# Spectral filters made in four 64x64 quadrants, two parts of making and then two pairs of products in turn

## The chip, the cores and the metric

One Trainium2 chip, 8 cores. Every core runs the same program on its own 4 of 32 samples and none waits for another. The metric is the device time of the slowest core, in microseconds. TensorE has two clock levels, 1.2 and 2.4 GHz; the profile gives the granted one as 0.5 and 1.0.

## The reference, cut to what matters

The model has six blocks; the last, a spectral transform unit (STU), is the one changed:

```
U_plus, U_minus = causal convolutions of u (and of u with alternating signs) with K=16 filters phi
out  = einsum('btkd,k,kde->bte', U_plus,  sigma**0.25, M_phi_plus)
out += einsum('btkd,k,kde->bte', U_minus, sigma**0.25, M_phi_minus)
out += sum_i shift(u, i) @ M_u[i]          # i = 0, 1, 2
```

It is done for four lengths (T, T/2, T/4, T/8) with four sets of matrices, weighted by one_hot(argmax) of four log weights. T is 1024, d and e run over 64 channels, all in float32.

## The kernel before

The causal convolution is done in the frequency domain, by blocks of 128 tokens (NBLK = 8 blocks), at NF = 128 frequencies of a transform of length 256. Frequencies go in NFG = 8 groups of FG = 16. `spectral_phase` calls three phases, each ended by all engines.

**`filter_phase`** makes three things. `psi` (the spectra of 35 filters and taps: real parts in partitions 0 to 63, imaginary parts in 64 to 127), by two 64-column matmuls for each block and a copy on ScalarE (line 2458). `spec` (the spectra of the tokens, for each frequency the pair real/imaginary and the pair turned by a quarter), by matmuls (line 2447) and three ScalarE copies each (lines 2465 to 2467). `mats` (the matrices of the chosen set, scaled), by VectorE from four pieces loaded by the SyncE queue (lines 2515, 2517). `mats` is block diagonal: VectorE first clears all of it (line 2477), makes the upper left block of 64x64 for every output channel e, and ScalarE copies it to the lower right (line 2472), at the very end of its list.

**`convolution_phase`** then makes, for every group g, the filters `filt` [128 partitions: real and imaginary parts over d; block, frequency, e], and multiplies them with `spec`.

- Making (`make`, line 2559): for each e one matmul of 128x128 weights `mats[:, e]` over the 128 columns of `psi[:, g]` (8 blocks x 16 frequencies). Half of the weights are zeros. Four e are a quad that fills a PSUM bank (3 banks in turn), 16 quads are a group. A quad is copied to `filt` by VectorE (even quads) or ScalarE (odd ones), 512 elements for each of 128 partitions (line 2603).
- Products (`multiply`, line 2573): for a pair of frequencies, 8 blocks x 2 frequencies of a matmul with 64-column weights, the even frequency to output partitions 0 to 63, the odd one to 64 to 127. A group has 8 pairs. Frequency 0 is special: its imaginary half is the highest frequency, with matrices of its own (`top`, lines 2549, 2580, 2607).
- Every float32 matmul stands as two records in the trace (a LDWEIGHTS and a MATMUL for each).
- Order on TensorE, written out by hand: `top`; the 16 quads of group 0; then for each g, quads 0 to 15 of group g+1, with a pair of products of group g behind each of the last eight. So nine quads stand in a row and then a quad and a pair take turns. A product waits until all of its group is copied, a copy until the group two before is multiplied, and ScalarE writes a finished group of products to `product` (line 2615).

**`synthesis_phase`** turns `product` back into tokens. Its loads start when the phase starts.

The last copies and the turn of work are in these lines:

```
for q in range(QUADS):
    make(0, q)
for g in range(NFG):
    for q in range(QUADS):
        if g + 1 < NFG:
            make(g + 1, q)
        if q >= QUADS - FG // 2:
            multiply(g, q - (QUADS - FG // 2))
```

Of the kernel before, what the change touches and what calls it, by code (L numbers as in the profile page):

```python
# [24 lines left out]
C = 64  # L25
# [2324 lines left out]
def filter_phase(nc, d, mats, psi, psi_top, active, spec):  # L2350
# [9 lines left out]
    with ExitStack() as ctx:  # L2360
# [29 lines left out]
        S = {n: sem(n) for n in "cleared empty quarter root top exp pieces doubled minus spectrum taken dft0 dft1 taken0 taken1".split()}  # L2390
# [60 lines left out]
        @block.scalar  # L2451
        def _(act):
            act.wait_ge(S["top"], 1)
            act.activation(st[:, 2], st[:, 1], ACT.Exp).then_inc(S["exp"], 1)
            for i in range(NBLK):
                act.wait_ge(S["spectrum"], i + 1)
                act.copy(psi_top[:, i:i + 1], spectra[i % 2][0:ROWS_F, NF:NF + 1])
                act.copy(psi[:, :, i, :], spectra[i % 2][:, 0:NF].rearrange("p (g f) -> p g f", f=FG)).then_inc(S["taken"], 1)
            for b in range(OWN):
                for h in range(2):  # L2460

                    act.wait_ge(S[f"dft{h}"], b + 1)
                    blocks = slice(h * (NBLK // 2), (h + 1) * (NBLK // 2))
                    both, turned = (spec[:, :, a, blocks, b].rearrange("p f n -> p n f") for a in range(2))
                    act.copy(both, out[b % 2][h].ap())
                    act.copy(turned[0:C], out[b % 2][h][C:P])
                    act.activation(turned[C:P], out[b % 2][h][0:C], ACT.Copy, scale=-1.0).then_inc(S[f"taken{h}"], 1)
            for piece in range(PIECES):

                act.wait_ge(S["pieces"], piece + 1)  # L2470
                e = slice(piece * EP, (piece + 1) * EP)
                act.copy(mats[C:P, e, C:P], mats[0:C, e, 0:C]).then_inc(S["doubled"], 1)

        @block.vector
        def _(dve):
            chain = Chain(dve, dve_chain)
            dve.memset(mats.ap(), 0.0).then_inc(S["empty"], 1)
# [29 lines left out]
            dve.wait_ge(S["empty"], 1)  # L2507
            for piece in range(PIECES):
                k = piece % 2
                dve.wait_ge(m_loaded[k], 16 * (piece // 2 + 1))  # L2510
                dst = mats[0:C, piece * EP:(piece + 1) * EP, 0:C]
                for i in range(SETS):
                    src = m_in[:, k, i, :].rearrange("p (e d) -> p e d", d=C)
                    if i == 0:
                        t = dve.tensor_scalar(dst, src, ws[0:C, 0:1], None, ALU.mult)
                    else:
                        t = dve.scalar_tensor_tensor(out=dst, in0=src, scalar=ws[0:C, i:i + 1], in1=dst, op0=ALU.mult, op1=ALU.add)
                    if i < SETS - 1:
                        chain.link(t)
                t.then_inc(S["pieces"], 1)  # L2520

def convolution_phase(nc, mats, psi, psi_top, spec, product):
# [4 lines left out]
    EQ = 4  # L2528
    QUADS = C // EQ
    BANKS = 3  # L2530
    with ExitStack() as ctx:
# [5 lines left out]
        made = [ctx.enter_context(nc.psum_tensor(f"g_made{k}", [P, EQ, NBLK, FG], F32)) for k in range(BANKS)]  # L2537
# [5 lines left out]
        S = {n: sem(n) for n in "made0 made1 taken0 taken1 top top_taken prod written".split()}  # L2543
# [3 lines left out]
        def _(pe):  # L2547
            for e in range(C):
                t = pe.matmul(top[:, e, :], mats[0:C, e, 0:C], psi_top.ap(), start=True, stop=True)
# [12 lines left out]
            def multiply(g, pair):  # L2562
                if pair == 0:
                    for k in range(2):
                        pe.wait_ge(S[f"taken{k}"], (g + 1) * QUADS // 2)
# [29 lines left out]
        def take(eng, copy, k):  # L2595
            for g in range(NFG):
                for q in range(k, QUADS, 2):
                    n = g * QUADS + q
# [6 lines left out]
                if k == 0 and g == 0:  # L2605
                    eng.wait_ge(S["top"], 1)
                    copy(filt_top.ap().rearrange("p i e -> p e i"), top.ap()).then_inc(S["top_taken"], 1)
                if k == 1 and g:
                    write(eng, copy, g - 1)
            if k == 1:  # L2610
# [126 lines left out]
def spectral_phase(nc, d):  # L2737

    with ExitStack() as ctx:
# [4 lines left out]
        mats = sb("mats", [P, C, P])  # L2744
        psi = sb("psi", [P, NFG, NBLK, FG])
# [8 lines left out]
def layouts(inputs):  # L2754
# [118 lines left out]
    out["stu_dft"] = np.stack([re, im_top], 1)  # L2873
    own = np.concatenate([re, -im, top[:, None]], 1)
# [49 lines left out]
```

## Time and profile before

| | us |
|---|---|
| median of 3 runs (1959.38, 1964.67, 2158.31) | 1964.67 |
| the profiled execution, its time | 1962.04 |
| its span (core 7, the slowest) | 1960.2 |
| spans of the 8 cores | 1950.3 to 1960.2 |
| TensorE busy in the span | 1735.3 (89%) |
| VectorE, ScalarE, GpSimd busy | 1170.2, 1081.4, 558.7 |
| granted TensorE clock, mean of core 7 | 0.927 |
| convolution phase of core 7, from the trace | 1722.03 to 1939.24 |

The span runs from the first instruction of the core to its last; the time of the execution is 1.8 us longer. Busy time of TensorE is the union of its matmul records, whose ends are modelled, so 89% is not 89% of what the array can do.

### The profile page before, as it was taken

The page shows a single profiled execution, that of the slowest core. Times are in us where ns is not written, and L with a number is a line of the kernel's source. Part 1 is how long each engine was busy: PE and PEld are TensorE (multiplying, and loading weights), DVE is VectorE, ACT ScalarE, POOL GpSimd, SP SyncE. Part 2 cuts the span into 40 slices and gives each one's busy share as a digit, 9 for nine tenths or more (in the row PEclk, how much of TensorE's full clock was granted, in tenths as well). Part 3 has the DMA queues.
Part 4 walks back from the last instruction along what each step waited for, and adds up shares of the span by engine and source line. Part 5 has one row for each costly group of instructions (what it writes and reads, how often), then busy time and mean ns, then how long its engine had stood idle before and what let it go on. Part 6 is the DMA issues. An engine that isn't in the chain of part 4 may idle for free. (4 is left out here: it accounts for less than half of the span.)

```text
span 1960.2 us, 41011 instructions; the slowest of 8 cores (1950.3 to 1960.2 us)
## 1 busy us (share of the span) xinstructions
PE 1735.3 (89%) x17578; PEld 1017.1 (52%) x17578; DVE 1170.2 (60%) x2354; ACT 1081.4 (55%) x1454; POOL 558.7 (29%) x429
## 2 busy tenths in 40 slices
PE   3999999999998399999999999987378997489998
PEld 1666676666665134333333333334214544489996
DVE  4677777777775367777777777741376642522332
ACT  1455555555554087778787878772104664533332
POOL 0044244344343333444444444430220101100000
PEclk9999999999999599999999999998658998578999
DMA  6322522423400101000000000000242300300002
GB/s 167 93 58 64 109 58 69 104 59 73 100 18 18 39 12 26 18 12 17 12 17 12 17 12 17 12 1 4 56 82 50 62 13 20 85 1 2 2 2 48
DMA packets 92173, 80.31 MB, mean 41 GB/s; under 512 B 71320, under 2 KB 74136, under 8 KB 90952
## 3 DMA queue, kind: packets, MB, share of 16 engines
q1 hardware_dynamic: 91988, 77.64, 17.4%
q8 instruction: 141, 2.31, 0.5%
q14 instruction: 44, 0.36, 0.1%
HBM read 61.79 MB, written 15.83 MB: 40 GB/s over the span
## 5 line engine op out<-in xcount | busy, mean ns | idle before, releaser
L1205 ACT ACTIVATE b_e<-b_scores,b_k 128x1024 f32<-128x1024 f32 x256 | 271.2, 1110 | 153.7 <-PE b_scores L1129 152.6
L1129 PE MATMUL b_scores<-b_qa,b_ka 64*128 64x512 f32 x1024 | 256.2, 619 | 2.3 <-DVE b_k L1271 2.3
L1214 ACT ACTIVATE b_e<-b_e 128x2048 f32<-128x2048 f32 x128 | 244.9, 1913 | 10.4
L1136 PE MATMUL b_attn<-b_e,b_xn 128*64 128x512 f32 x1024 | 247.9, 605 | 1.5 <-ACT b_e L1214 1.5
L2603 DVE COPY g_filt<-g_made 128x512 f32<-128x512 f32 x64 | 67.0, 1046 | 152.3 <-PE g_made L2559 152.3
L1002 POOL TENSOR_TENSOR b_st<-b_st,b_minus_half 128x8 f32<-128x8 f32 x64 | 105.0, 1641 | 179.8 <-DVE b_st L1239 179.8
L1136 PEld LDWEIGHTS b_attn<-b_e,b_xn 128*64 128x64 f32 x1024 | 62.1, 136 | 171.9 <-issue 127.9
L1129 PEld LDWEIGHTS b_scores<-b_qa,b_ka 64*128 64x128 f32 x1024 | 88.6, 187 | 110.1 <-issue 101.0
L2603 ACT COPY g_filt<-g_made 128x512 f32<-128x512 f32 x64 | 67.1, 1048 | 138.9 <-PE g_made L2559 138.9
L2559 PE MATMUL g_made<-w_psi,w_mats 128*128 128x128 f32 x1024 | 135.1, 289 | 0.0
L2210 DVE TENSOR_REDUCE c_top<-c_rows 128x1 f32<-128x512 f32 (+3 forms) x192 | 102.2, 555 | 52.4 <-PE c_rows L1880 33.5
L2103 ACT ACTIVATE c_p<-c_keys 128x512 f32<-128x512 f32 (+3 forms) x192 | 90.0, 492 | 73.2 <-PE c_keys L1899 46.9
L2559 PEld LDWEIGHTS g_made<-w_psi,w_mats 128*128 128x128 f32 x1024 | 124.0, 199 | 1.2
L244 POOL TENSOR_TENSOR a_st<-a_st,a_minus_half 128x2 f32<-128x2 f32 x32 | 22.4, 701 | 322.0 <-DVE a_st L754 246.8
L304 PE MATMUL a_ps<-a_image,a_mixed_w 128*64 128x512 f32 x384 | 92.3, 614 | 1.2 <-DVE a_sm L687 1.2
L1006 POOL TENSOR_TENSOR b_qk<-b_qk 128x1024 f32<-128x1024 f32 x32 | 60.5, 1892 | 114.8 <-DVE b_qk L1259 114.8
L997 POOL TENSOR_TENSOR b_sqr<-b_cen 128x512 f32<-128x512 f32 x64 | 66.5, 1040 | 92.2 <-DVE b_cen L1233 92.2
L1877 PE MATMUL c_rows<-c_ks,c_qs 96*128 96x512 bf16 (+3 forms) x192 | 75.6, 398 | 12.4 <-DMA c_ks<-bounce_scratch 5.8
L2705 POOL COPY i_staged<-w_product 128x512 f32<-128x512 f32 x4 | 4.0, 1047 | 262.2 <-POOLq L85 262.2
L1246 DVE TENSOR_TENSOR b_xn<-b_cen,b_st 128x512 f32<-128x512 f32 (+1 forms) x64 | 67.0, 1047 | 17.4 <-POOL b_st L1002 17.4
L573 ACT COPY a_ft<-a_ps 64x512 f32<-64x512 f32 x64 | 37.1, 580 | 72.0 <-PE a_ps L382 71.2
L1896 PE MATMUL c_keys<-c_qs,c_ks 99*128 99x512 bf16 (+3 forms) x192 | 66.1, 355 | 10.9 <-DMA c_ks<-bounce_scratch 5.9
(356 smaller groups left out, 3563.5 us busy)
## 6 DMA issues: line engine op xcount, KB each, us to landing
a_image<-xp_dram SPq DMA_DIRECT2D x64, 289.0 KB, 8.2
a_xs<-xc_dram SPq DMA_DIRECT2D x16, 512.0 KB, 6.5
a_xr<-x_dram SPq DMA_DIRECT2D x32, 256.0 KB, 9.5
x_scratch<-a_x SPq DMA_DIRECT2D x32, 256.0 KB, 2.9
b_x2in<-x_scratch SPq DMA_DIRECT2D x32, 256.0 KB, 2.6
bounce_scratch<-c_parts SPq DMA_DIRECT2D x8, 384.0 KB, 4.4
c_qs<-bounce_scratch SPq DMA_DIRECT2D x24, 128.0 KB, 5.1
f_m_in<-stu_m_dram SPq DMA_DIRECT2D x4, 560.0 KB
```

Source lines behind the costliest of these rows:

```text
L304: pe.matmul(ps1[yp * C:(yp + 1) * C, s, 0:512], mixed_w[:, e, s * COLUMNS + t * C:s * COLUMNS + (t + 1) * C], image[:, 2 * e + s, yp:yp + ...
L1002: pool.tensor_tensor(st[k][:, 2], st[k][:, 3], minus_half.ap(), ALU.pow).then_inc(S[f"rstd{k}"], 1)
L1129: t = pe.matmul(scores[:, kb % 2, h * HT:(h + 1) * HT], ka[rows, m % 2, kb * P:(kb + 1) * P], qa[rows, m % 2, :], start=True, stop=True)
L1136: t = pe.matmul(attn[h * C:(h + 1) * C, m % 2, :], xn[:, m % 3, token_block(kb), :], e2[:, kb % 4, h * HT:(h + 1) * HT], start=(kb == 0), ...
L1205: act.activation(e1[:, kb % 4], scores[:, kb % 2], ACT.Exp, bias=k2[:, m % 2, kb * 32:kb * 32 + 1]).then_inc(S["e1"], 1)
L1214: act.activation(e2[:, pair], e1[:, pair], ACT.Exp).then_inc(S["e2"], 2)
L1246: dve.tensor_tensor(out, cen[k][:, :, from_channel:C], per_tile(st[k][:, 2], C - from_channel), ALU.mult)\
L1877: t = pe.matmul(rows_ps[:, n % 2, 0:hi - lo], qs[0:R, slot, h, qb * P:(qb + 1) * P], ks[0:R, slot, h, lo:hi], start=True, stop=not diagonal)
L2103: act.activation(p[:, (g % 2) * H + h, 0:hi - lo], keys_ps[:, n % 2, 0:hi - lo], ACT.Exp).then_inc(S["e"], 1)
L2210: dve.tensor_reduce(top[:, lo // 512, h * KB + qb:h * KB + qb + 1], rows_ps[:, n % 2, 0:hi - lo], X, ALU.max, negate=True)\
L2559: t = pe.matmul(made[n % BANKS][:, x], mats[:, q * EQ + x, :], psi[:, g], start=True, stop=True)
L2603: copy(filt[g % 2][:, :, :, q * EQ:(q + 1) * EQ].rearrange("p i f x -> p x (i f)"), made[n % BANKS].ap().rearrange("p x i f -> p x (i f)") ...
```

## The change

- `mats` loses its zeros: it is [128, 64, 64], the same 64x64 matrices in both halves of the partitions. VectorE's clearing of it (line 2477) and the wait for that go. ScalarE's copy at the end of `filter_phase` stays, with packed output.
- `psi` is stored with even and odd frequencies of a group apart (8 each). The odd frequencies have real and imaginary halves exchanged, in the constants `stu_basis` and `stu_dft`, so in `psi` and `spec` alike.
- `make` works on parts of 8 e (8 parts in a group, 2 sets of banks). For each e there are four matmuls of 64x64 weights over 64 columns: both halves of the partitions, for even and odd frequencies. Even ones go straight, odd ones to the other half of the output, so each of the four uses another quadrant of the array. Two of them, of different input halves, write the same bank in different partitions.
- After each part VectorE copies the bank of the even frequencies and ScalarE that of the odd ones, 512 elements each, with a step of two frequencies in `filt`.
- The order on TensorE: two parts of group g+1, then two pairs of products of group g, four times a group; ahead of it all 8 parts of group 0.

```diff
-                act.copy(psi[:, :, i, :], spectra[i % 2][:, 0:NF].rearrange("p (g f) -> p g f", f=FG)).then_inc(S["taken"], 1)
+                act.copy(psi[:, :, :, i, :], spectra[i % 2][:, 0:NF].rearrange("p (g f r) -> p g r f", f=FG // 2, r=2)).then_inc(S["taken"], 1)
...
-                act.copy(mats[C:P, e, C:P], mats[0:C, e, 0:C]).then_inc(S["doubled"], 1)
+                act.copy(mats[C:P, e], mats[0:C, e]).then_inc(S["doubled"], 1)
...
-            dve.memset(mats.ap(), 0.0).then_inc(S["empty"], 1)
...
-            dve.wait_ge(S["empty"], 1)
...
-                dst = mats[0:C, piece * EP:(piece + 1) * EP, 0:C]
+                dst = mats[0:C, piece * EP:(piece + 1) * EP]
...
-    EQ = 4
-    QUADS = C // EQ
-    BANKS = 3
+    EQ = 8
+    PARTS = C // EQ
+    BANKS = 2
...
-        made = [ctx.enter_context(nc.psum_tensor(f"g_made{k}", [P, EQ, NBLK, FG], F32)) for k in range(BANKS)]
+        made = [[ctx.enter_context(nc.psum_tensor(f"g_made{k}{par}", [P, EQ, NBLK, FG // 2], F32)) for par in range(2)] for k in range(BANKS)]
...
-                    before = n - BANKS
-                    pe.wait_ge(S[f"taken{before % 2}"], before // 2 + 1)
+                    for par in range(2):
+                        pe.wait_ge(S[f"taken{par}"], n - BANKS + 1)
                 for x in range(EQ):
-                    t = pe.matmul(made[n % BANKS][:, x], mats[:, q * EQ + x, :], psi[:, g], start=True, stop=True)
-                t.then_inc(S[f"made{n % 2}"], 1)
+                    for par in range(2):
+                        for part in range(2):
+                            rows, to = slice(part * C, (part + 1) * C), (part + par) % 2 * C
+                            t = pe.matmul(made[n % BANKS][par][to:to + C, x], mats[rows, q * EQ + x, :], psi[rows, g, par],
+                                          start=True, stop=True)
+                t.then_inc(S["made"], 1)
...
-            for q in range(QUADS):
+            for q in range(PARTS):
                 make(0, q)
             for g in range(NFG):
-                for q in range(QUADS):
+                for q in range(0, PARTS, 2):
                     if g + 1 < NFG:
                         make(g + 1, q)
-                    if q >= QUADS - FG // 2:
-                        multiply(g, q - (QUADS - FG // 2))
+                        make(g + 1, q + 1)
+                    multiply(g, q)
+                    multiply(g, q + 1)
...
-                for q in range(k, QUADS, 2):
-                    n = g * QUADS + q
-                    eng.wait_ge(S[f"made{k}"], n // 2 + 1)
-                    if q == k and g >= 2:
+                for q in range(PARTS):
+                    n = g * PARTS + q
+                    eng.wait_ge(S["made"], n + 1)
+                    if q == 0 and g >= 2:
 
                         eng.wait_ge(S["prod"], g - 1)
-                    copy(filt[g % 2][:, :, :, q * EQ:(q + 1) * EQ].rearrange("p i f x -> p x (i f)"),
-                         made[n % BANKS].ap().rearrange("p x i f -> p x (i f)")).then_inc(S[f"taken{k}"], 1)
+                    copy(filt[g % 2][:, :, par:FG:2, q * EQ:(q + 1) * EQ].rearrange("p i f x -> p x i f"),
+                         made[n % BANKS][par].ap()).then_inc(S[f"taken{par}"], 1)
...
-        mats = sb("mats", [P, C, P])
-        psi = sb("psi", [P, NFG, NBLK, FG])
+        mats = sb("mats", [P, C, C])
+        psi = sb("psi", [P, NFG, 2, NBLK, FG // 2])
...
-    out["stu_dft"] = np.stack([re, im_top], 1)
-    own = np.concatenate([re, -im, top[:, None]], 1)
+    odd = freq % 2 == 1
+    out["stu_dft"] = np.stack([np.where(odd, -im, re), np.where(odd, re, im_top)], 1)
+    own = np.concatenate([re, np.where(odd, im, -im), top[:, None]], 1)
```

## Rows read from the trace of the kernel before

**Rows 1.** Stretches of the convolution phase: length, busy time (records) by engine, clock, DMA.

```profile
1722.03:1735.78 13.75, 13.72 (x129) 13.72 (x129) 0.00 (x0) 0.00 (x0) 0.00 (x0) 0.50 0.01 1
1735.78:1761.21 25.43, 25.43 (x201) 25.31 (x200) 13.24 (x13) 12.29 (x12) 0.00 (x0) 0.88 0.00 1
1761.21:1765.06 3.85, 3.85 (x50) 3.27 (x49) 1.02 (x1) 0.25 (x1) 0.00 (x0) 1.00 0.02 4
1765.06:1785.98 20.92, 20.92 (x283) 19.51 (x281) 3.14 (x3) 4.11 (x4) 0.00 (x0) 0.67 0.01 2
1785.98:1810.11 24.13, 24.13 (x388) 23.00 (x385) 8.38 (x8) 8.97 (x10) 0.00 (x0) 1.00 0.01 2
1810.11:1930.89 120.78, 120.74 (x1924) 115.01 (x1920) 41.92 (x40) 44.99 (x46) 0.00 (x0) 1.00 0.01 2
1930.89:1939.24 8.35, 7.64 (x256) 7.58 (x256) 0.00 (x0) 1.17 (x2) 0.00 (x0) 1.00 0.02 4
```

**Rows 2.** Groups of instructions in the convolution phase: busy us, mean ns, idle before, releaser.

```profile
L2559 PE MATMUL g_made<-w_psi,w_mats 128*128 128x128 f32 x1024 | 135.1, 289 | 0.0
L2603 ACT COPY g_filt<-g_made 128x512 f32<-128x512 f32 x64 | 67.1, 1048 | 138.9 <-PE g_made L2559 138.9
L2603 DVE COPY g_filt<-g_made 128x512 f32<-128x512 f32 x64 | 67.0, 1046 | 152.3 <-PE g_made L2559 152.3
L2615 ACT COPY w_product<-g_prod 128x512 f32<-128x512 f32 x8 | 4.7, 587 | 7.3 <-PE g_prod L2573 7.2
```

**Rows 3.** Timeline of one group's turn on TensorE: start, us, what, count.

```profile
1785.98 8.12 PEld L2559 LDWEIGHTS g_made<-w_psi,w_mats 128*128 128x128 f32 x72
1794.21 1.01 PEld L2573 LDWEIGHTS g_prod<-w_spec,g_filt 128*64 128x64 f32 x32
1795.25 0.97 PEld L2559 LDWEIGHTS g_made<-w_psi,w_mats 128*128 128x128 f32 x8
1796.34 1.01 PEld L2573 LDWEIGHTS g_prod<-w_spec,g_filt 128*64 128x64 f32 x32
1796.44 1.08 ACT L2603 COPY g_filt<-g_made 128x512 f32<-128x512 f32 x1 [1.97 <-PE g_made L2559]
```

**Rows 4.** Timeline, products of the last group alone.

```profile
1930.94 7.58 PEld L2573 LDWEIGHTS g_prod<-w_spec,g_filt 128*64 128x64 f32 x256 [0.19 <-issue]
```

**Rows 5.** Timeline, a convolution of the first block in four quadrants: matmuls, first weight loads.

```profile
47.97 2.85 PE L314 MATMUL a_ps<-a_image,a_mixed_w 64*64 64x512 f32 x24
47.97 0.21 PEld L314 LDWEIGHTS a_ps<-a_image,a_mixed_w 64*64 64x64 f32 x8 [0.82 <-issue]
```

**Rows 6.** A stretch of line 1119 alone: two diagonal quadrants that write one bank.

```profile
739.60:740.61 1.01, 1.01 (x4) 0.19 (x4) 1.00 0.26 58
```

**Rows 7.** A stretch of line 1911 alone (four column tiles, 64 columns each).

```profile
1646.00:1646.22 0.22, 0.22 (x24) 0.22 (x16) 1.00 0.00 0
```

**Rows 8.** Queue, kind, packets, MB, share of 16 engines, from 1736 to 1939 us.

```profile
q8 instruction: 24, 0.39, 0.8%
```

**Rows 9.** Timeline at the 1.2 GHz clock: a pair of products, a quad.

```profile
1766.41 1.79 PEld L2573 LDWEIGHTS g_prod<-w_spec,g_filt 128*64 128x64 f32 x32 [0.22 <-issue]
1768.22 1.78 PEld L2559 LDWEIGHTS g_made<-w_psi,w_mats 128*128 128x128 f32 x8
1770.23 1.79 PEld L2573 LDWEIGHTS g_prod<-w_spec,g_filt 128*64 128x64 f32 x32 [0.22 <-issue]
```

**Rows 10.** Timeline of the filter phase and the start of the next.

```profile
1670.38 6.88 DVE L2477 MEMSET w_mats<- 128x8192 f32 x1 [8.47 <-issue]
1675.64 2.11 POOL L2419 TENSOR_TENSOR f_one<-f_sigma,f_quarter 128x1 f32<-128x1 f32 x1
1685.98 0.15 ACT L2457 COPY w_psi_top<-f_spectra 64x1 f32<-64x1 f32 x1 [0.96 <-PE f_spectra L2437]
1690.33 6.45 PE L2447 MATMUL f_out<-f_dft,f_u 128*64 128x128 f32 x80 [3.11 <-DMA f_u<-u_scratch]
1704.89 3.90 DVE L2517 SCALAR_TENSOR_TENSOR w_mats<-f_m_in,f_ws,w_mats 64x1024 f32<-64x1024 f32 x3
1717.32 3.87 ACT L2472 COPY w_mats<-w_mats 64x1024 f32<-64x1024 f32 x4
```

More of the change, by code:

```diff
@@ L2389, in filter_phase @@
         dft_loaded = sem("dft_loaded")
-        S = {n: sem(n) for n in "cleared empty quarter root top exp pieces doubled minus spectrum taken dft0 dft1 taken0 taken1".split()}
+        S = {n: sem(n) for n in "cleared quarter root top exp pieces doubled minus spectrum taken dft0 dft1 taken0 taken1".split()}
         loads = [(alt.ap(), "stu_alt"), (sigma.ap(), "stu_sigma"), (logits.ap(), "stu_logits"),
@@ L2542, in convolution_phase @@
         filt_top = ctx.enter_context(nc.sbuf_tensor("g_filt_top", [C, NBLK, C], F32))
-        S = {n: sem(n) for n in "made0 made1 taken0 taken1 top top_taken prod written".split()}
+        S = {n: sem(n) for n in "made taken0 taken1 top top_taken prod written".split()}
         block = ctx.enter_context(nc.Block())
@@ L2548, in _ @@
             for e in range(C):
-                t = pe.matmul(top[:, e, :], mats[0:C, e, 0:C], psi_top.ap(), start=True, stop=True)
+                t = pe.matmul(top[:, e, :], mats[0:C, e, :], psi_top.ap(), start=True, stop=True)
             t.then_inc(S["top"], 1)
             def make(g, q):
-                n = g * QUADS + q
+                n = g * PARTS + q
                 if n >= BANKS:
-                    before = n - BANKS
-                    pe.wait_ge(S[f"taken{before % 2}"], before // 2 + 1)
+                    for par in range(2):
+                        pe.wait_ge(S[f"taken{par}"], n - BANKS + 1)
                 for x in range(EQ):
-                    t = pe.matmul(made[n % BANKS][:, x], mats[:, q * EQ + x, :], psi[:, g], start=True, stop=True)
-                t.then_inc(S[f"made{n % 2}"], 1)
+                    for par in range(2):
[4 more added lines that the diff above has]
+                t.then_inc(S["made"], 1)
             def multiply(g, pair):
@@ L2564, in multiply @@
                     for k in range(2):
-                        pe.wait_ge(S[f"taken{k}"], (g + 1) * QUADS // 2)
+                        pe.wait_ge(S[f"taken{k}"], (g + 1) * PARTS)
                     if g >= 2:
@@ L2584, in multiply, with take @@
                     t.then_inc(S["prod"], 1)
-            for q in range(QUADS):
+            for q in range(PARTS):
                 make(0, q)
             for g in range(NFG):
-                for q in range(QUADS):
+                for q in range(0, PARTS, 2):
                     if g + 1 < NFG:
                         make(g + 1, q)
-                    if q >= QUADS - FG // 2:
-                        multiply(g, q - (QUADS - FG // 2))
-        def take(eng, copy, k):
+                        make(g + 1, q + 1)
+                    multiply(g, q)
+                    multiply(g, q + 1)
+        def take(eng, copy, par):
             for g in range(NFG):
-                for q in range(k, QUADS, 2):
-                    n = g * QUADS + q
-                    eng.wait_ge(S[f"made{k}"], n // 2 + 1)
-                    if q == k and g >= 2:
+                for q in range(PARTS):
+                    n = g * PARTS + q
+                    eng.wait_ge(S["made"], n + 1)
+                    if q == 0 and g >= 2:
                         eng.wait_ge(S["prod"], g - 1)
-                    copy(filt[g % 2][:, :, :, q * EQ:(q + 1) * EQ].rearrange("p i f x -> p x (i f)"),
-                         made[n % BANKS].ap().rearrange("p x i f -> p x (i f)")).then_inc(S[f"taken{k}"], 1)
-                if k == 0 and g == 0:
+                    copy(filt[g % 2][:, :, par:FG:2, q * EQ:(q + 1) * EQ].rearrange("p i f x -> p x i f"),
+                         made[n % BANKS][par].ap()).then_inc(S[f"taken{par}"], 1)
+                if par == 0 and g == 0:
                     eng.wait_ge(S["top"], 1)
                     copy(filt_top.ap().rearrange("p i e -> p e i"), top.ap()).then_inc(S["top_taken"], 1)
-                if k == 1 and g:
+                if par == 1 and g:
                     write(eng, copy, g - 1)
-            if k == 1:
+            if par == 1:
                 write(eng, copy, NFG - 1)
```

## The prediction

> **What bounds the kernel now.** The page first: TensorE is busy 89% of the span, the others 60% and less. The page's chain only follows the last phase back to its loads, so I cut the changed stretch. The table of stretches [rows 1] shows 217 us from the first `top` matmul to the last copied product, in which TensorE is busy for all but about 1 us. In the groups of that stretch [rows 2] the matmuls of making have no idle time before them, while the copies of VectorE and ScalarE are 67 us each and stood idle for 139 and 152 us, released by TensorE. So TensorE sets the time here, copies have room, and what is taken from TensorE comes off the end, as each core runs alone and the next phase starts when this one stops.
>
> Next, what one group costs TensorE. In the timeline [rows 3] 72 weight loads of making (9 quads) take 8.12 us: 0.113 us a record. A pair of products is 32 records; the last group, products alone [rows 4], has 256 in 7.58 us: 0.0296 a record, 0.947 a pair. A quad and a pair in turn take 1796.34 - 1794.21 = 2.13 us, though 8 x 0.113 + 0.947 = 1.85: the two changes of shape cost 0.28 us. A full group is 24.13 us, and five more are 120.78, or 24.16 each [rows 1].
>
> **The change, part by part.** Each sum is against the profiled execution (1962.04 us, its span 1960.2 and 1.8 around it); the median of the runs is 2.6 above it.
>
> 1. *The rate of a quadrant.* Not in the trace for these matmuls, so from its neighbours. Products are two column tiles at a time; each has 64 columns of weights and at most 64 moving ones, and a record every 0.0296 us is one every 0.059 for each tile. A quadrant has the same 64 columns of weights and 64 moving, so I take 0.059 per tile, and four tiles at once if the array allows: 0.0148 a record. Three rows bear on "if". The image convolution [rows 5] puts 24 records of 512 columns in four quadrants into 2.85 us, 0.119 each, where single matmuls of 512 columns at the making's rate (128 columns in 0.113) would take 0.45: nearly four at once, and eight weight loads fall in 0.21 us. Line 1911 starts 16 loads in 0.22 us [rows 7], 0.014 each, so TensorE can be fed at that pace, at least for a moment. Line 1119 [rows 6] writes one bank from two diagonal quadrants, as the change does: four records of 512 columns in 1.01 us, which is 0.25 each, two at a time. The ends: 0.014 [rows 7] and 0.059 (one at a time). I take 0.0148, since rows 5 is nearest in shape.
>
> On that last point a page speaks against the change. The Trainium skill, "TensorEngine Tiling (Array Packing)", section Restrictions and Gotchas, says that different row tiles cannot access the same PSUM bank simultaneously. If the chip kept them apart here, two quadrants would run at a time, and the sum would be that of the second rival; line 1119's row contradicts it where the partitions differ.
>
> 2. *Making.* An e is 4 matmuls, 8 records: 8 x 0.0148 = 0.118 us, against 2 x 0.113 = 0.226. A part of 8 e is 64 records, 0.947 us; the same as a pair of products.
>
> 3. *Groups 1 to 6.* Eight parts 7.58, eight pairs 7.58, four turns instead of eight at 0.28 each 1.12: 16.28 us instead of 24.12. Six times 7.84 is **47.1 us**. Changes between 64x64 and 128x64 are not in a row here; I take the same 0.28, ends 0 and 0.56, so 6.7 us either way over six groups.
>
> 4. *The copies.* There are still 128 of 512 elements, 64 for each engine, at 1.05 us. Per group that is 8.4 us, 9.0 with ScalarE's write of 0.59 [rows 2], below 16.28. In the steady turn a part's bank is needed again 4 us after it was filled. The step in `filt` doubles; packed copies of that size are 0.587, these 1.05, and I bound the new one by another such factor, 1.87. Even then it is 15 us a group, still under. Taken: 1.05. PSUM sets: a part waits for both engines and the copies of two parts before. After two parts in a row come two pairs (1.9 us), which cover both copies. ScalarE's write waits for the last pair with its eight copies already done; the next copy is due a part later (0.95 us), more than 0.59.
>
> 5. *The start, without cover.* Ten parts now stand in a row ahead of the first product (before: 25 quads, 25.43 us [rows 1]). Here the copies decide: with two sets, two parts take one making, one copy and two hand-overs (a copy starts 0.1 us after the next matmul [rows 3]): 0.95 + 1.05 + 0.3 = 2.3, so 1.15 a part. The clock stands at 1.2 GHz first: a mean of 0.88 over 25.43 us is 6.1 us at half. There a part costs what 64 records at half the pair's pace do: 32 product records are 1.79 us [rows 9], so 64 in four tiles are 1.79 too, 3.4 parts in 6.1 us. The rest: 6.6 x 1.15 = 7.6. Sum 13.7, **11.7 us** saved. With copies of 1.87 it is 5 us less.
>
> 6. *The rest of group 0.* Before: 7 turns of 2.13 would be 14.9 us; the row has 20.92 at a mean clock of 0.67 [rows 1], so low clock costs 6.1. The first pair with its `top` matmuls (3.85 us) is the same code. After: 7 pairs, 6 parts and 3 turns are 6.6 + 5.7 + 0.8 = 13.1; I leave the 6.1 in: 19.2, **1.7 us** saved. The ends: all of the 6.1 gone, or as much again lost.
>
> 7. *`top`, the last group, the last phase*: unchanged (13.75, 8.35 us).
>
> 8. *The filter phase.* The clearing of 6.88 us goes. VectorE then starts when the constants are there, at the latest at 1675.64 when GpSimd uses them, instead of 1677.26; TensorE's spectra come up to 1.6 us earlier. That is hidden: the token spectra wait 3.11 us for the load of `u`, and from there ScalarE's list is full until its copies of `mats` end at 1721.2 [rows 10]. The SyncE queue isn't touched. If VectorE's clearing also slowed GpSimd's, ahead of those loads, up to 2 us come back; taken 0. VectorE ends the pieces at 1708.8, ScalarE reaches them at 1717.3: 8.5 us of cover. The copies of `mats` have packed output now and are on the path; 1024 elements in 0.97 us are no slower per element than a packed 512 in 0.587, so 0. The `psi` copies read every other element; they have 0.96 us of idle time before each, so 0, and without that cover at most 8 x 0.3.
>
> Sum: 47.1 + 11.7 + 1.7 = 60.5. 1962.04 - 60.5 = **1902 us**.
>
> **The rivals.**
>
> *A. TensorE is not fed fast enough.* For: the change makes 4096 records of making from 1024, and nothing in the trace runs below 0.0296 a record for more than a moment; rows 7 is 16 records. Between the ends 0.0148 and 0.0296 I take 0.022: a part 1.41, a group 20.0 (saves 24.9), the start 3 + 14.1 = 17.1 (saves 8.3), the rest of group 0 22.0 (loses 1.1). **1930 us**.
>
> The Trainium skill has a rule of this sort, "TensorE: Matmul & The Clock Gate", Part 1: matmuls never start closer than about 25 ns, however few columns. By that figure the sum would be 20 us saved, an estimate of 1942; the 16 loads in 0.22 us [rows 7] speak against it where tiles differ.
>
> *B. Two quadrants at a time*, as the shared bank or the common columns would force. For: all steady rows with small matmuls are two at a time. Against: rows 5 and 6. Then 0.0296 a record, a part 1.89, a group 23.85 (saves 1.6 in six), the start 21.9 (saves 3.5), the rest of group 0 24.9 (loses 4.0): **1961 us**, no change.
>
> *C. Slower: the clock falls.* In the steady turn of before it is 1.00 for 145 us, but after the pair with 64x64 `top` matmuls it stood low for most of 20.92 us [rows 1], and in the changed kernel 64x64 matmuls are half of the work. All at 1.2 GHz: a part and a pair 1.79 each, a change of shape 0.3, a group 29.8 (loses 34), the start 17.9 (saves 7.5), the rest of group 0 24.2 (loses 3.3), the last group 14.3 (loses 6.6): **1999 us**. It is slower than before once some 60% of the phase is at the low level. Against: rows 5 is 64x64 work at full pace, and products alone ran at 1.00 [rows 1].
>
> *D. One quadrant at a time*: 0.059 a record, 3.78 a part: 89 us lost in six groups and 30 in the rest, **2081 us**. Only if the exchange of halves makes each matmul wait for its predecessor; rows 5 says no.
>
> **How the numbers follow.** Forecast 0.73, A 0.08, B 0.09, C 0.05, D 0.05. Faster by over 2% (under about 1925; 2% is about what a measurement of this kernel can tell from no change): the forecast and a quarter of A, 0.75. Within 2%: the rest of A, B, and the half of C that is nearer, 0.17. Slower: D and half of C, 0.08. The forecast's own range: 1889 (low clock of group 0 gone, 2 us in the filter phase, turns 5 us cheaper) to 1920 (slow copies 5, turns 7, clock 6). The range of 8 in 10 adds A up to 0.026 a record: 1889 to 1945.
>
> **What would show it.** A steady group near 16.3 us between two of ScalarE's product writes; 64 loads of making in about 0.95 us; the first product some 13.7 us after the first making, with copies back to back in between; TensorE still without idle time in the turns. A: gaps released by issue. B: 1.9 us a part. C: clock of 0.5 after the start. Wrong altogether: TensorE idle in the steady turn, released by `g_filt` copies.

## The result, and the profile after

The kernel of after takes 1941.2 and 1944.7 us in its undisturbed runs, beside 1964.7 us for the median of before: a ratio of 0.989 (0.986 to 0.992). That is 1% faster and lies within the 2% that count as no change; forecast were 1902 us, 3% faster. (The median over all four runs, 2028 us, holds two in which one die ran at a lower clock; those are left out throughout.) The traced run is one of the two, 1944.69 us with a span of 1942.9. The direction held. Of a saving of 60.5 us, 17 came. The time lies at the very end of the range that was given 8 chances in 10 (1889 to 1945), and what lies above 1920 was in it for rival A alone. In the mean of the eight cores the span fell by 21.6 us (1955.9 to 1934.3); the slowest core of after is one of four that ran the last group at the low clock (step 7 below).

The stretches of the convolution phase on the slowest core, as in [rows 1]: length, then busy time (records) of PE, PEld, DVE, ACT, POOL, then the clock, DMA share and GB/s. The first is the start, the second the rest of group 0 with its first pair, the third groups 1 to 6, the fourth the last group.

```profile
1734.08:1752.05 17.97, 13.71 (x645) 12.65 (x644) 12.28 (x10) 11.72 (x9) 0.00 (x0) 0.88 0.02 4
1752.05:1774.50 22.45, 20.58 (x664) 19.42 (x665) 8.97 (x7) 9.02 (x8) 0.00 (x0) 0.85 0.02 4
1774.50:1907.50 133.00, 108.00 (x4612) 101.75 (x4614) 61.84 (x48) 65.60 (x55) 0.00 (x0) 0.97 0.02 5
1907.50:1921.10 13.60, 13.60 (x256) 13.50 (x254) 0.00 (x0) 0.57 (x1) 0.00 (x0) 0.50 0.01 2
```

Against the forecast: six groups 133.0 instead of 97.7 (**+35.3**), the start 17.97 instead of 13.7 (**+4.3**), the rest of group 0 22.45 instead of 23.05 (3.85 and 19.2; -0.6), the last group 13.6 instead of 8.35 (**+5.3**). `top` starts 1.4 us earlier and is 0.3 shorter, and the last phase is 0.8 longer. The sum is +43.4; 1942.9 is 43.2 above the forecast span of 1899.7.

The third row is where the gain stayed: TensorE, which had no idle time in this stretch before [rows 1], stands still for 25 of 133 us. The timeline of weight loads in two turns of it (start, us, what, count, idle time before and its releaser) shows how:

```profile
1779.74 0.43 PEld L2560 LDWEIGHTS g_made<-w_psi,w_mats 64*64 64x64 f32 x23
1780.88 1.65 PEld L2560 LDWEIGHTS g_made<-w_psi,w_mats 64*64 64x64 f32 x105 [0.70 <-issue]
1782.59 0.77 PEld L2575 LDWEIGHTS g_prod<-w_spec,g_filt 128*64 128x64 f32 x23
1784.72 1.30 PEld L2575 LDWEIGHTS g_prod<-w_spec,g_filt 128*64 128x64 f32 x41 [1.36 <-issue]
...
1790.00 1.95 PEld L2575 LDWEIGHTS g_prod<-w_spec,g_filt 128*64 128x64 f32 x64
1791.97 1.96 PEld L2560 LDWEIGHTS g_made<-w_psi,w_mats 64*64 64x64 f32 x128
1794.00 0.71 PEld L2575 LDWEIGHTS g_prod<-w_spec,g_filt 128*64 128x64 f32 x21
1795.81 1.36 PEld L2575 LDWEIGHTS g_prod<-w_spec,g_filt 128*64 128x64 f32 x43 [1.10 <-issue]
1797.19 1.36 PEld L2560 LDWEIGHTS g_made<-w_psi,w_mats 64*64 64x64 f32 x84
1799.43 0.78 PEld L2560 LDWEIGHTS g_made<-w_psi,w_mats 64*64 64x64 f32 x44 [0.88 <-issue]
```

Two things are to be seen. Undisturbed, the turn is as forecast: 128 records of making in 1.96 us, 0.0153 each (step 1 took 0.0148), two pairs in 1.95, and from one pair of pairs to the next 1794.00 - 1790.00 = 4.0 us; four such turns are 16.0 us a group (step 3 took 16.28). And the stops don't care where in a turn they fall, in the middle of a part or of a pair: between one and the next lie 105 + 23 = 128 records, and 43 + 84 = 127. A record is a weight load and a matmul, so that is 256 instructions. The waits of TensorE from 1774 to 1907 us (us in total, times, longest):

```profile
PEld g_made L2560 <- issue: 14.8, 21, 1.6
PEld g_prod L2575 <- issue: 14.2, 12, 1.7
```

33 stops, 29.0 us, and none of weight for a copy. Between each stop and the next lie 127 or 128 records, three times 255, where one was passed over. 96.0 for the turns, 29.0 and at most 4.3 (8.5 us of the 133 at 1.2 GHz) make 129.3; 3.7 us I can't assign. The instruction queue in the same stretch (packets, MB, share):

```profile
q8 instruction: 37, 0.61, 1.8%
```

37 packets in 133 us, one every 3.6 us; before it was 18 in 144.9 us, one in 8.1. Each is 16 KB. Read one by one, the packets and the stops mesh: the packets that start at 1778.19, 1782.07, 1793.26 and 1796.83 are there at 1779.40, 1783.40, 1794.30 and 1797.98, and TensorE goes on at 1780.88, 1784.72, 1795.81 and 1799.43, always 1.3 to 1.5 us later. The next packet starts 1.0 to 1.7 us after that. So the cycle is about 1.1 of transfer, 1.4 until it is used and 1.1 until the next is asked for, and in the mean of these 37 it allows 256 instructions in 3.6 us: 0.014 us each, 0.028 a record. A turn has 128 records of making and 64 of products, 1.5 cycles or 5.4 us for what takes TensorE 4.0. Four turns are 21.6 us a group.

The copies (busy us, mean ns, idle before and releaser):

```profile
L2606 ACT COPY g_filt<-g_made 128x512 f32<-128x512 f32 x64 | 82.8, 1362 | 89.0 <-PE g_made L2560 88.9
L2606 DVE COPY g_filt<-g_made 128x512 f32<-128x512 f32 x64 | 82.3, 1333 | 115.8 <-PE g_made L2560 115.7
```

They are 1.33 and 1.36 us instead of 1.05 [rows 2], and still idle for longer than they work.

### The profile page after: what moved, and what is told of

It is laid out like the page before. It is cut to its first block and busy times, and to the rows that moved or that the text cites. A ratio compares the mean times of both kernels' runs of the same rounds, so it can differ in the third digit from the quotient of the medians.

```text
span 1942.9 us, 47216 instructions; the slowest of 8 cores (1927.7 to 1942.9 us)
## 1 busy us (share of the span) xinstructions
PE 1689.2 (87%) x20650; PEld 971.3 (50%) x20650; DVE 1179.0 (61%) x2353; ACT 1095.4 (56%) x1454; POOL 557.1 (29%) x429
## 5 line engine op out<-in xcount | busy, mean ns | idle before, releaser
L1214 ACT ACTIVATE b_e<-b_e 128x2048 f32<-128x2048 f32 x128 | 244.6, 1911 | 10.4
L2606 DVE COPY g_filt<-g_made 128x512 f32<-128x512 f32 x64 | 82.3, 1333 | 115.8 <-PE g_made L2560 115.7
L2606 ACT COPY g_filt<-g_made 128x512 f32<-128x512 f32 x64 | 82.8, 1362 | 89.0 <-PE g_made L2560 88.9
L2560 PE MATMUL g_made<-w_psi,w_mats 64*64 64x64 f32 x4096 | 81.2, 232 | 16.8 <-issue 14.9
L2575 PE MATMUL g_prod<-w_spec,g_filt 128*64 128x32 f32 (+7 forms) x2048 | 77.2, 231 | 14.3 <-issue 14.3
L2560 PEld LDWEIGHTS g_made<-w_psi,w_mats 64*64 64x64 f32 x4096 | 73.3, 144 | 21.4 <-issue 18.2
L2575 PEld LDWEIGHTS g_prod<-w_spec,g_filt 128*64 128x64 f32 x2048 | 72.5, 152 | 17.9 <-issue 15.7
```

What stands on the lines that cost most here:

```text
L1214: act.activation(e2[:, pair], e1[:, pair], ACT.Exp).then_inc(S["e2"], 2)
L2560: t = pe.matmul(made[n % BANKS][par][to:to + C, x], mats[rows, q * EQ + x, :], psi[rows, g, par], start=True, stop=True)
L2575: t = pe.matmul(prod[g % 2][rows, pair, 0:parts, i * OWN:], filt[g % 2][:, i, f], spec[:, g * FG + f, 0:parts, 0:NBLK - i].rearrange("p a ...
L2606: copy(filt[g % 2][:, :, par:FG:2, q * EQ:(q + 1) * EQ].rearrange("p i f x -> p x i f"), made[n % BANKS][par].ap()).then_inc(S[f"taken{par ...
```

## The experiments

The theories, as the expectations name them: **F**, the fetch of instructions holds TensorE, so that the count of its instructions sets the time. Its rivals, which the expectations call **T** where they are taken together, put the time in the matmuls themselves (mixed quadrants), in their order (changes of shape, the runs of parts), or in the copies (their wider step, or the two engines at once). "Instructions" are those of TensorE: a record is two. Times of single runs stand beside 1962 to 1965 us for before on the same chip.

**More instructions, no more matmuls.** In after, and as a control in before, nine waits ahead of each `e` (each `x` of `make`) that are long satisfied:

```diff
                 for x in range(EQ):
+                    for _ in range(9):
+                        pe.wait_ge(S["top"], 1)
```

After: 

> The changed kernel with nine more waits ahead of the eight records of each e, all on a semaphore that has long been reached; they make four instructions of TensorE for each e, 256 a group, besides the 1545 that a group has. Theory F (instructions don't arrive fast enough: every 256 instructions of TensorE need about 3.6 us to be fetched): 1801 instructions are 7.0 packets, a group takes 25.3 us instead of 21.7, and the phase about 28 us more. Rival T (the stalls come from the quadrants, the changes of shape or the copies): a satisfied wait costs next to nothing, a group stays at 21.7 us (up to 22.5 if each wait instruction costs 3 ns).

Before: 

> The kernel before with the same nine waits ahead of each e: 1029 instead of 773 instructions a group. Theory F: 4.0 packets at 3.6 us are 14.5 us, below the 24.1 of its group, so the group stays at 24.1 to 24.4. If the added wait instructions cost time themselves (60 ns each), a group grows by 15 us here as in the changed kernel.

And one wait, which rides on a matmul, in after: 

> The changed kernel with one more wait ahead of each e, which rides on the first matmul and makes no instruction of its own. Theory F: a group stays at 21.7 us. If a wait on a matmul itself stops the run of loads (rival to what the run with nine waits shows), a group grows by 64 times some 50 ns, 3 us.

Measured: 2109.9, 2076.4 and 1948.5 us. A group of after takes 42.6 us, with the whole phase at a clock of 0.50; a group of before takes 37.5 instead of 24.13, at 1.00. Eight packets more in the whole run (173 against 165, and 149 against 141) say how many instructions the waits became: 2048, or 256 a group. The control decides what the pair is worth: before has room for them, with a packet every 8 us and no stops, and it still lost 13.4 us a group, 52 ns for each. Such a wait costs time of its own, and in after the clock stayed low as well. So the pair can't tell F from its rivals; it was the wrong tool. Six groups of each, after with the waits first:

```profile
1816.70:2072.10 255.40, 249.41 (x4612) 206.17 (x4614) 62.93 (x48) 66.63 (x55) 0.00 (x0) 0.50 0.01 3
1820.70:2045.40 224.70, 216.03 (x2304) 162.75 (x2304) 49.80 (x48) 53.30 (x55) 0.00 (x0) 1.00 0.01 2
```

The timeline of the control's weight loads shows the work broken up between waits:

```profile
1787.30 0.30 PEld L2561 LDWEIGHTS g_made<-w_psi,w_mats 128*128 128x128 f32 x2 [0.25 <-issue]
1787.81 1.18 PEld L2561 LDWEIGHTS g_made<-w_psi,w_mats 128*128 128x128 f32 x6 [0.21 <-issue]
```

The single wait left the groups at 22.3 us, within their scatter (20.9 to 24.3).

**The order.** One part and one pair in turn in after (twice as many changes of shape, the same instructions):

```diff
-                for q in range(0, PARTS, 2):
+                for q in range(PARTS):
                     if g + 1 < NFG:
                         make(g + 1, q)
-                        make(g + 1, q + 1)
                     multiply(g, q)
-                    multiply(g, q + 1)
```

> The changed kernel with one part and one pair in turn, so eight turns a group instead of four. Theory F: TensorE waits for instructions anyway, the same 1545 instructions a group take 21.7 us as before, within 0.5, and the added changes of shape (4 times 0.28 us) vanish in shorter stalls. Rival T (TensorE itself is the bound): 22.8 us or more a group, 7 us more over the phase.

Measured: 1945.1 us, and the same stops in the timeline, 127 or 128 records apart. Six groups on the slowest core, in the table of stretches, and their two largest waits of weight loads:

```profile
1778.70:1914.10 135.40, 111.25 (x4599) 102.58 (x4588) 63.63 (x49) 66.40 (x56) 0.00 (x0) 1.00 0.02 4
PEld g_made L2560 <- issue: 19.2, 23, 1.3
PEld g_prod L2575 <- issue: 9.1, 12, 1.1
```

TensorE's own work, at 17.1 us a group, is not the bound. But the added changes of shape did not quite vanish in shorter stops, as F had it: the groups take 21.4 to 23.6 us, 22.5 in the mean of all cores, where after has 21.8 (and 22.2 to 22.3 in the three runs that change nothing in the order), and F allowed 0.5 more. The packets come every 3.75 us instead of 3.6, so the cycle is not a fixed time, and what lengthens it was not tried. That the total is the same is in part chance: the clock stood at 1.00 here, in the last group too (7.9 us).

Then the order alone, in before: four quads, then two pairs, with the matmuls of before:

```diff
-                for q in range(QUADS):
+                for q in range(0, QUADS, 4):
                     if g + 1 < NFG:
-                        make(g + 1, q)
-                    if q >= QUADS - FG // 2:
-                        multiply(g, q - (QUADS - FG // 2))
+                        for k in range(4):
+                            make(g + 1, q + k)
+                    multiply(g, q // 2)
+                    multiply(g, q // 2 + 1)
```

> The kernel before with only the order changed: four quads of 128x128 making, then two pairs of products, four times a group, nothing in quadrants. By the rows of before, four turns fewer at 0.28 us: a group 23.0 instead of 24.13 us, 7 to 8 us less over the phase, ratio 0.996. It has 773 instructions a group, so theory F sees no stall. If the order were the whole of the measured gain of the change, the ratio would be 0.989.

Measured: 1951.4 us, 0.993 (0.991 to 0.995). A turn of it, in the timeline of weight loads:

```profile
1786.09 1.95 PEld L2573 LDWEIGHTS g_prod<-w_spec,g_filt 128*64 128x64 f32 x64
1788.06 3.65 PEld L2559 LDWEIGHTS g_made<-w_psi,w_mats 128*128 128x128 f32 x32
1791.83 1.95 PEld L2573 LDWEIGHTS g_prod<-w_spec,g_filt 128*64 128x64 f32 x64
```

And its six groups, in the table of stretches:

```profile
1782.40:1920.10 137.70, 137.70 (x2310) 134.33 (x2312) 49.99 (x48) 54.32 (x54) 0.00 (x0) 1.00 0.01 2
```

22.95 us a group in every core, no idle time, clock 1.00. So of the 24.13 - 22.17 = 1.96 us that a group of after's slowest core saves, the order gives 1.2 by itself, without quadrants. The change, priced at 7.84 us a group for both together, is worth 0.8 more than that. The two don't simply add up: where instructions are the limit, as in after, the order has little left to give (the run above). In the whole time, the order alone gives 14 us (7 to 8 were expected) of the 20 or so that after gains. Besides 7 from the groups, some 5 come from the start, as 20 quads stand ahead of the first product instead of 25 (19.60 us instead of 25.43).

**The copies.** A packed step in `filt` (256 bytes between elements instead of 512):

```diff
-        filt = [... [P, NBLK, FG, C], F32)) for k in range(2)]
+        filt = [... [P, NBLK, 2, FG // 2, C], F32)) for k in range(2)]
```

> The changed kernel with even and odd frequencies kept apart in the filters too, so that a copy writes with the step of the kernel before (256 bytes instead of 512). If the doubled step is what made a copy 1.34 us instead of 1.05, copies fall to 1.05 and the start, where copies set the pace, gets 2 to 3 us shorter. If two engines copying at the same moment is the cause, copies stay at 1.34. In a steady group theory F sees no change either way: 21.7 us.

Measured: 1944.2 us, and the copies are still 1.34 and 1.35 us in the median. The step is not what makes them slow. Next, ScalarE waits for VectorE's copy of the same part, so that the two don't run together:

```diff
                     eng.wait_ge(S["made"], n + 1)
+                    if par:
+                        eng.wait_ge(S["taken0"], n + 1)
```

> The changed kernel with ScalarE's copy of each part waiting for VectorE's of the same part, so the two never copy at the same moment. If two copies at one moment slow each other, a copy falls from 1.34 to about 1.05 us on each engine; if their shape (innermost run of 8) costs it, it stays. The steady group stays at 21.8 by theory F, since 4.3 us of copies fit a turn of 5.4 us; the start, where copies have no cover, gets up to 5 us longer.

Measured: 1944.6 us. The groups of instructions:

```profile
L2608 DVE COPY g_filt<-g_made 128x512 f32<-128x512 f32 x64 | 65.3, 1043 | 137.1 <-PE g_made L2560 136.9
L2608 ACT COPY g_filt<-g_made 128x512 f32<-128x512 f32 x64 | 65.1, 1038 | 114.8 <-DVE g_filt L2608 114.6 <-issue 0.2
```

Alone, each copy is back at 1.04 us: it is their running at the same time that costs 0.3. In before the two engines took quads in turn. And the time hardly moves whether a copy takes 1.04 or 1.36 or starts 1.04 late, so copies are not the limit of the steady turn. Six groups, 22.1 us each:

```profile
1779.90:1912.60 132.70, 108.63 (x4609) 102.69 (x4608) 48.68 (x48) 51.98 (x55) 0.00 (x0) 0.96 0.02 5
```

**Fewer instructions.** Two groups are made at once: each matmul of making moves 128 columns (the frequencies of one parity of two groups, in eight blocks) instead of 64, so there are 2048 of them instead of 4096, for the same products and the same number and size of copies to `filt`. The filters then stand in four sets instead of two, and the products are written over the token spectra that are used up. The core of the edit:

```diff
-    EQ = 8
+    EQ = 4
-        made = [[... [P, EQ, NBLK, FG // 2], F32)) for par in range(2)] for k in range(BANKS)]
+        made = [[... [P, EQ, NBLK, FG], F32)) for par in range(2)] for k in range(BANKS)]
-                for q in range(0, PARTS, 2):
-                    if g + 1 < NFG:
-                        make(g + 1, q)
-                        make(g + 1, q + 1)
+                for q in range(0, FG // 2, 2):
+                    if g // 2 + 1 < NFG // 2:
+                        make(g // 2 + 1, g % 2 * (PARTS // 2) + q)
+                        make(g // 2 + 1, g % 2 * (PARTS // 2) + q + 1)
```

> Quadrants with twice the moving columns: the filters of two groups are made at once (128 moving columns), parts of four e, four sets of filters in place of two; the products are unchanged and are written over the token spectra that are used up. 2048 records of making instead of 4096, so 1030 instructions a group, 4.0 packets. Theory F: fetching allows 14.5 us a group, the array then decides: making 7.2 (records of 128 columns, four at once, 0.028 each), products 7.6, turns 1.1, so about 16 us a group instead of 21.7; the start is longer (18 parts at 1.1 to 1.4 us, 25 us instead of 18). The phase is 25 to 35 us shorter than that of the changed kernel, the time about 1910, ratio to before 0.97. Rival T (four quadrants don't keep up for long, or the shared bank holds them): 20 us a group or more and a time above 1935.

Measured: 1896.4 us, 0.965 (0.963 to 0.966). A turn of it, in the timeline of weight loads:

```profile
1786.85 1.95 PEld L2575 LDWEIGHTS g_prod<-w_spec,g_filt 128*64 128x64 f32 x64 [0.17 <-issue]
1788.82 1.74 PEld L2560 LDWEIGHTS g_made<-w_psi,w_mats 64*64 64x64 f32 x64
1790.73 1.95 PEld L2575 LDWEIGHTS g_prod<-w_spec,g_filt 128*64 128x64 f32 x64 [0.17 <-issue]
```

Five of its groups, in the table of stretches:

```profile
1781.20:1858.70 77.50, 77.50 (x2566) 73.67 (x2567) 50.85 (x40) 53.88 (x45) 0.00 (x0) 1.00 0.02 4
```

The instruction packets of that stretch:

```profile
q8 instruction: 20, 0.33, 1.8%
```

15.5 us a group in all cores, TensorE without idle time, and a packet every 3.88 us, just above the 3.6 that after gets in the mean. Making is only 11% cheaper here on TensorE than in after (1.74 us instead of 1.96 for the same elements, 0.9 us in four turns), and the group is 6.7 us shorter. 4.8 of them are the stops (29.0 in six groups), 0.5 the shorter turn (3.88 for 4.0 us), at most 0.7 the low clock; the rest stays open. The whole gained more than was expected (1910 us), as no core has a slow last group either. But the edit changes more than the count, so one more pair:

**Products left out.** In after, and in the version with two groups, `multiply` does only the first of its eight blocks `i` (the other seven are not computed), 32 records of products a group instead of 256:

```diff
-                for i in range(NBLK):
+                for i in range(1):
```

After: 

> The changed kernel with seven of eight blocks of every product left out (the output is not the reference's): 4 records of products a pair instead of 32, the making and its copies as they are. A group is 1024 instructions of making, 64 of products and 9 waits, 1097, or 4.3 packets. Theory F (a packet of 256 instructions needs about 3.6 us): 15.4 us a group, with stalls in the makings. Rival T (nothing but the array, the shapes and the copies binds): 8 parts at the 1.34 us of their copies, 11 us a group.

Two groups: 

> The same blocks of the products left out of the kernel that makes two groups at once (the output is not the reference's). The same 8 copies by each engine a group, the same quadrants and turns, but 512 + 64 + 9 = 585 instructions a group, 2.3 packets. Both theories: the copies bind, 8 x 1.34 = 10.8, so about 11 us a group; theory F puts it 4 us below the kernel with 64 columns, rival T puts both at the same 11 us.

Measured: 1893.7 and 1857.6 us. After with few products, in the timeline of weight loads:

```profile
1787.23 1.49 PEld L2560 LDWEIGHTS g_made<-w_psi,w_mats 64*64 64x64 f32 x94 [1.28 <-issue]
1788.78 0.31 PEld L2575 LDWEIGHTS g_prod<-w_spec,g_filt 128*64 128x64 f32 x8
1789.44 0.48 PEld L2560 LDWEIGHTS g_made<-w_psi,w_mats 64*64 64x64 f32 x25 [0.34 <-DVE g_filt L2606]
1791.05 1.60 PEld L2560 LDWEIGHTS g_made<-w_psi,w_mats 64*64 64x64 f32 x103 [1.13 <-issue]
```

Its six groups, in the table of stretches:

```profile
1769.70:1868.70 99.00, 67.11 (x3224) 58.97 (x3216) 61.41 (x49) 64.04 (x55) 0.00 (x0) 1.00 0.02 4
```

Their instruction packets:

```profile
q8 instruction: 25, 0.41, 1.8%
```

16.5 us a group, with a third of TensorE's time idle, at a clock of 1.00. 544 records a group are 4.25 packets: 3.9 us each, where F had expected 3.6 and 15.4 a group. Some of that is waits for copies, which come on top here (the second line):

```profile
PEld g_made L2560 <- issue: 28.7, 24, 1.5
PEld g_made L2560 <- DVE g_filt L2606: 5.4, 20, 0.4
PEld g_prod L2575 <- issue: 2.7, 2, 1.4
```

From one stop by issue to the next lie 94 + 8 + 25 = 127 records again, although seven eighths of the products, and their time, are gone. The version with two groups has 288 records and 11.2 us a group, the eight copies' 10.8 and little else (its packets: 11 in 55.9 us). Five of its groups:

```profile
1774.60:1830.50 55.90, 51.80 (x1423) 41.66 (x1412) 50.59 (x41) 51.93 (x47) 0.00 (x0) 1.00 0.01 3
```

Work on TensorE, changes of shape, copies and waits are the same or nearly so in the two; the count of the making's instructions is what differs, and with it 5.3 us. The first version's stops by issue are 31.4 us in six groups, or 5.2 each. With the copies' own time as its floor, the second can't say how short the first would be without stops, only that 11.2 us is possible where 16.5 were taken. The pair speaks for F, and against a cost that lies in the products or in the changes to them.

**The best of them.** With the stops gone, the version with two groups has its start left: 25.2 us until the first product, copies back to back at 1.34 us. There the 64 `top` matmuls (13.5 us at 1.2 GHz, ahead of all making) can run between parts, while TensorE waits for copies:

```diff
-            for e in range(C):
-                t = pe.matmul(top[:, e, :], mats[0:C, e, :], psi_top.ap(), start=True, stop=True)
-            t.then_inc(S["top"], 1)
+            def tops(q):
+                for e in range(4 * q, 4 * q + 4):
+                    t = pe.matmul(top[:, e, :], mats[0:C, e, :], psi_top.ap(), start=True, stop=True)
+                if q == PARTS - 1:
+                    t.then_inc(S["top"], 1)
             ...
             for q in range(PARTS):
                 make(0, q)
+                tops(q)
```

> The kernel that makes two groups at once, with the 64 matmuls for the highest frequency no longer ahead of the making but four behind each of the first 16 parts, where TensorE waits for the copies (1.34 us a part against 0.9 of making). The 13.5 us that they take alone, at 1.2 GHz, are hidden: by the copies' pace the start stays at 25 to 27 us. Time 1883 to 1887 against 1896, ratio to before 0.958. If the low clock lasts longer for it, as the making then starts after an idle stretch, up to 4 us of this are lost.

Measured: 1889.6 us, 0.961 (0.957 to 0.965), its lowest run 1887.5: a few us more than expected. On its slowest core the start is

```profile
1726.81:1753.94 27.13, 26.64 (x704) 26.15 (x704) 22.53 (x18) 22.58 (x17) 0.00 (x0) 0.89 0.01 3
```

27.1 us with `top` in it, where the version above takes 13.5 and 25.2 one after the other: 11.5 us fewer in the phase, of which the runs show 7 at the end. This core came into the phase at 1726.8 us, the slowest one of the version above at 1723.0, and these 3.8 us are most of the rest; the eight cores of this run start it between 1712.1 and 1726.9 us.

## Why the prediction was wrong, and where it was right

- **Step 1, the rate of a quadrant: right.** 0.0153 us a record over 128 records (0.0148 forecast), four at once, both row halves into one bank. So rivals B and D fall. By the rule of the Trainium skill, "TensorEngine Tiling (Array Packing)", Restrictions and Gotchas, that different row tiles can't access the same bank at the same time, it should have been two at a time; the trace doesn't agree for halves that write different partitions.
- **Step 2** follows: a part 0.98 us (0.947).
- **Step 3: the one that failed, by 35.3 of 43.4 us.** Its sum is right for TensorE's own work (16.0 a group by the undisturbed turn, 16.28 forecast) and wrong as a time, since it took for granted that instructions come as fast as they are used. That was rival A, and the prediction had its row. The failed argument stands there: 16 KB packets, some 125 records each, 1.08 us each, "so one fetch at a time allows 0.0087 a record". The first two are right. The third is how long a packet is on its way, and not how long it takes from one packet to the next; the trace of before could not show that, since it asked for one only every 8 us. The cycle is 3.6 us in the mean, so the bound is 0.028 a record, twice what the quadrants need and near the slow end of what rival A allowed (0.0296). Rival A, priced between 0.0148 and 0.0296 at 0.022 for making alone, came to 20.0 a group and 1930 us. It left out that products go through the same queue: 768 records at 0.028 are 21.6 us, and 22.17 were measured. Sixteen loads [rows 7] show the pace of the array, and not that of the supply, as rival A itself said.
- The Trainium skill's figure of 25 ns ("TensorE: Matmul & The Clock Gate", Part 1) gave an estimate of 1942 us, and 1941 and 1945 came. That is chance: no such floor is in the trace, where 128 weight loads with their matmuls stand 15.3 ns apart. The mean of 28 ns is made of these and of the stops.
- **Step 4, the copies: the term wrong, the conclusion right.** 1.33 and 1.36 us instead of 1.05, within the bound of 1.87, but for another reason than the step in `filt`: the two engines now copy at the same time, and when they don't it is 1.04. 64 of them a phase and 0.3 each cost nothing in the steady turn, as the run with copies in turn shows.
- **Step 5, the start: 18.0 us instead of 13.7.** Ten parts are 640 records, five packets, and five cycles of 3.6 would be 18.0; but the timeline shows both causes at work, three stops by issue with 2.9 us and five waits for copies with 2.3. Which of them would be left if the other went was not separated. The run with copies in turn took 20.3.
- **Step 6: right to 0.6 us, by luck.** The low clock cost 3.4 us (a mean of 0.85 over 22.45) instead of 6.1, and two stops by issue took 2.1 that the step did not have. In before, this low clock differs widely from core to core: the stretch, first pair included, took 20.3 to 30.9 us.
- **Step 7: `top` right, the last group missed.** 13.6 us instead of 8.35 on the slowest core, because the clock stood at 0.50 throughout. Four of eight cores had that, the other four took 7.5 to 7.7. The versions without stops (the order alone, two groups) had 7.5 and a clock of 1.00 in all eight cores. Among those with stops some cores were low and some not: two of eight with the packed step, none with one part and one pair in turn. With nine waits in after, where the fetch stops nothing (no idle time over 0.3 us), all cores were low throughout, and with the same waits in before none was. So neither the stops nor the 64x64 matmuls explain it alone, and what brings it about stays open. (Rival C's 29.8 us for a group at the low clock and the 13.4 of the waits make 43.2; 42.6 came.) It is rival C's price, in one group, and it costs the slowest core 5 to 6 us; rival C's reason, 64x64 matmuls as such, does not hold for the version with two groups, which has them at 1.00.
- **Step 8, nothing from the filter phase: right.** From the first loads to `top` it moved by less than the cores differ.
- **What would show it:** "A: gaps released by issue" is what the trace shows.

The chance of 0.08 for A was the mistake behind the number. It rested on one division, and the time in it was a transfer's, not a cycle's.

## What to carry to other kernels

Count TensorE's instructions as a resource of its own. Running four quadrants at once lets matmuls follow each other faster, but each still needs a weight load and a matmul from the queue, and in this kernel, where they would follow faster than every 0.028 us over more than 128 of them, the array only waited. If a kernel comes near that, let each matmul move more columns: 128 moving columns for 64, still in four quadrants, turned the 1.1% into 3.5%.

## What the runs showed of the hardware that was not expected

- TensorE used 256 instructions (one 16 KB packet) per 3.6 us in the mean of 37 packets, and per 3.7 to 3.9 in other versions that stopped; over a single packet's worth it ran at 1.96 us for 256. The packet's own transfer is 0.9 to 1.4 us of that.
- After TensorE had stopped every 128 records for six groups, it ran the last one at 1.2 GHz in four of eight cores, 13.6 us for the 7.5 of the others. With short breaks at waits in the same 64x64 work it ran all six groups at 1.2 GHz in all cores.
- Two copies of 128x512 from PSUM, one by VectorE and one by ScalarE, take 1.04 us each in turn and 1.33 to 1.36 at once.
- A satisfied wait instruction on TensorE costs some 52 ns when it doesn't ride on a matmul (13.4 us for 256 a group, in the kernel of before).
- Two quadrants on different rows write different partitions of one PSUM bank at the full pace of four quadrants (0.0153 us a record).
